# Head of a recurrent layer: x of block 6 asked for after block 5 has landed, second half of a weight unit after its first half

**Profile.** One profiled execution on the slowest core, in us unless ns is written; L12 is line 12 of the kernel. 1 busy time (PEld: TensorE's weight loads), 2 busy tenths in 40 slices (PEclk: granted clock), 3 DMA queues, 4 the chain that ended last, 5 costly groups with the idle time before them and its releaser, 6 DMA issues.

```text
span 722.3 us, 10838 instructions; the slowest of 8 cores (720.1 to 722.3 us)
## 1 busy us (share of the span) xinstructions
PE 694.2 (96%) x3816; PEld 368.9 (51%) x3816; DVE 518.3 (72%) x657; ACT 281.0 (39%) x445; POOL 109.6 (15%) x144
## 2 busy tenths in 40 slices
PE   1899999999999999999999999999999999999995
PEld 1447644456666666666665444444444444444444
DVE  6867589967777767777778679879454542259877
ACT  4956751043434434335223735431333332210650
POOL 1000101001010000101000000010102003958750
PEclk9999999999999999999999999999999999999998
DMA  8997194543864959567342943770766936958995
GB/s 248 195 214 166 29 212 85 85 117 71 221 129 106 195 129 224 128 143 148 86 117 88 309 172 117 180 127 1 115 113 102 169 94 136 170 94 170 235 227 186
DMA packets 24985, 105.66 MB, mean 146 GB/s; under 512 B 2658, under 2 KB 2786, under 8 KB 19426
## 3 DMA queue, kind: packets, MB, share of 16 engines
q0 software_dynamic: 14912, 50.34, 42.3%
q1 hardware_dynamic: 10016, 54.61, 23.2%
q10 hardware_dynamic: 4, 0.02, 0.0%
HBM read 138.51 MB, written 8.39 MB: 203 GB/s over the span
## 4 chain that ended last, share of the span: by engine, by line
PE 91%; DMA 5%; DVE 1%; issue 1%; DVEq 1%; POOL 0%; ACT 0%; SPq 0%; ACTq 0%; POOLq 0%
PE ps L515 35%; PE ps L527 15%; PE ps L613 13%; PE ps L553 13%; PE ps L382 6%; DMA wR<-wr 4%; PE ps L496 4%; PE ps L485 4%; DMA xs<-x 1%; PE ps L369 1%; DVE zt L1234 0%; POOL wR L1320 0%; DVE zr L1313 0%; DVE bst_end L1277 0%; DVE ps L1215 0%
## 5 line engine op out<-in xcount | busy, mean ns | idle before, releaser
L515 PE MATMUL ps<-mova,wR 128*128 128x384 f16 x768 | 127.4, 326 | 0.1
L515 PE MATMUL ps<-movb,wR 128*128 128x384 f16 x768 | 127.4, 326 | 0.0
L527 PE MATMUL ps<-wq,xn 128*128 128x512 bf16 x512 | 110.7, 379 | 0.0
L613 PE MATMUL ps<-wo,att 128*128 128x512 bf16 (+1 forms) x528 | 109.5, 369 | 0.0
L515 PEld LDWEIGHTS ps<-mova,wR 128*128 128x128 bf16 x768 | 75.1, 98 | 49.9 <-issue 0.4
L515 PEld LDWEIGHTS ps<-movb,wR 128*128 128x128 bf16 x768 | 75.2, 98 | 49.6
L527 PEld LDWEIGHTS ps<-wq,xn 128*128 128x128 f16 x512 | 50.1, 98 | 60.3
L613 PEld LDWEIGHTS ps<-wo,att 128*128 128x128 bf16 x528 | 51.7, 98 | 57.2
L1042 DVE TENSOR_TENSOR kv<-ps,ek 128x384 f32<-128x384 f32 x48 | 26.6, 557 | 52.3 <-PE ps L515 50.9
L762 ACT ACTIVATE ek<-ps,hb 128x128 f32<-128x128 f32 x16 | 5.9, 369 | 119.5 <-PE ps L515 119.5
L1174 DVE TENSOR_TENSOR att<-sg,att 128x512 bf16<-128x512 bf16 x32 | 14.6, 455 | 44.4 <-ACT sg L843 44.4
(11 more groups left out here) (157 smaller groups left out, 940.7 us busy)
## 6 DMA issues: line engine op xcount, KB each, us to landing
stg<-wf SPq DMA_DIRECT2D x32, 1024.0 KB, 8.4
xs<-x SPq DMA_DIRECT2D x9, 1024.0 KB, 9.9
wR<-wk POOLq DMA_DIRECT2D x16, 512.0 KB, 10.8
wR<-wv POOLq DMA_DIRECT2D x16, 512.0 KB, 10.7
wo<-wo POOLq DMA_DIRECT2D x16, 512.0 KB, 15.7
wR<-wr POOLq DMA_DIRECT2D x10, 512.0 KB, 11.6
wR<-wg POOLq DMA_DIRECT2D x8, 512.0 KB, 9.4
wS<-wg POOLq DMA_DIRECT2D x8, 512.0 KB, 8.7
```

The costliest lines, as they stand in the source:

```text
L515: p = e.matmul(ps[bank[t]][:, 0:384], k.unit[k.slot[(mat, u)]][:, ic, 128 * oc:128 * oc + 128], mov[:, ic, 384 * j:384 * j + 384], start=i ...
L527: return e.matmul(ps[bank[("f", s, tb)]][:, :], k.xn[:, ic, 130 + 128 * tb:258 + 128 * tb], k.wq[s % 2][ic // 4][:, ic % 4, :], start=ic = ...
L613: t = e.matmul(ps[bank[("o", tb, s)]][:, 0:n], k.att[:, ic, 128 * tb:128 * tb + 128], w, start=ic == 0, stop=ic == 15)
```

**Old kernel.**

| what | value |
|---|---|
| median of three runs | 723.64 us (723.51 to 724.02) |
| profiled execution, its own time | 723.83 us |
| its span on the slowest core | 722.3 us |
| spans of the eight cores | 720.1 to 722.3 us |
| PE (TensorE) busy | 694.2 us, 96% of the span |
| PE's share of the chain that ended last | 91% |
| DMA's share of that chain | 5% (4% `wR<-wr`, 1% `xs<-x`) |

**Reference program.**

```python
xn = _layernorm(x)                                  # x: (2, 4096, 2048)
prev = concat([xn[:, 1:2], xn[:, :-1]], axis=1); xx = prev - xn
r = (xn + xx * tm_r) @ Wr.T                         # all weights 2048 x 2048
k = (xn + xx * tm_k) @ Wk.T
v = (xn + xx * tm_v) @ Wv.T
g = sigmoid((xn + xx * tm_g) @ Wg.T)
w = exp(-exp(time_decay))
wkv = scan over t: out = (a + e^(u+k) v) / (b + e^(u+k)); a = w a + e^k v; b = w b + e^k
s = _layernorm((sigmoid(r) * wkv * g) @ Wo.T) * ln_g + ln_b
f = silu(xn @ ternary(weight).T + bias)
out = x + s * f
```

**Change tried.** Two waits are altered. GpSimd asks for the second half of unit 2 when the first half has landed, no longer when block 5 of x has. SyncE waits for block 5 to have landed before it asks for block 6.

```diff
@@ gpsimd_program
     feed("wr", 1)
     e.wait_ge(*k.loaded("wr", 1, 8))
     feed_half("wr", 2, 0)
-    e.wait_ge(*k.x_loaded(5))
+    e.wait_ge(*k.loaded("wr", 2, 0))
     feed_half("wr", 2, 1)
     e.wait_ge(*k.x_loaded(6))
     feed("wr", 3)
@@ sync_program
     load_x(5)
     e.wait_ge(k.xhm.sem, k.xhm[(2, 0)])
+    e.wait_ge(*k.x_loaded(5))
     load_x(6)
     e.wait_ge(*k.loaded("wr", 2, 0))
     e.wait_ge(k.xhm.sem, k.xhm[(3, 0)])
     load_x(7)
```

**Estimate beforehand.** TensorE was taken to run nearly without a gap from 43.5 us to the end. The 0.86 us gain can't be kept and the two delays overlap, so it loses about 0.8 us: 724.4 us, range 722.8 to 726.2 us.

**Effect.** Run time went up by 1.1%.

The changed kernel takes 731.75 us (median of four runs, 731.66 to 732.07), the kernel before 723.67 us in the same sets of runs: a ratio of 1.0108, 95% interval 1.0096 to 1.012. It is slower by 8.1 us. The ratios here are estimates over sets of runs and differ a little from the quotient of the two medians.

The account below looks back on a forecast made before the run.

Parts of the forecast that it names:

- The first half lands several microseconds earlier, and the 0.86 us wait goes: TensorE's wait until unit 2's first half lands at 43.5 us: 0.86 us idle, expected to go; all the change can give.
- Block 6 lands 0.3 to 1.9 us later and costs TensorE about that: At block 6's transposes: asked for at about 36.9 us, it lands at 43.7 to 45.3 us, with no slack seen.
- The second half, asked for at 39 to 41 us, beside block 7, takes 8 to 9 us and is up to 2 us late: Second half of unit 2: lands at 47 to 50 us, where TensorE took it at 47.94 us before.
- A wait costs its own length: TensorE after the waits: a shift of its work at about 50 us goes through to the end.
- The two delays overlap, so TensorE loses about 0.8 us; at best the 0.86 us is saved whole: In TensorE's order, block 6's and the second half's delays don't add: 724.4 us; if both transfers land sooner, 722.8 us.

**Why the prediction was wrong.**

The main cause: the second half of unit 2 takes 13.0 us to land, because the landing of the first half, which now releases it, releases blocks 7 and 8 of x, 2 MB, at the same moment. On the slowest core it lands at 53.0 us, TensorE stands for 5.85 us, and the granted clock then falls to 0.50. With blocks 7 and 8 held until the second half has landed, and nothing else changed, it lands in 5.4 us and the kernel takes 724.99 us, a ratio of 1.0007 to the kernel before, against 1.0108 for the change.

- *The first half lands several microseconds earlier, and the 0.86 us wait goes.* Right: it took 5.8 to 8.1 us on the eight cores of the changed kernel, against 11.77 us on the slowest core before, and TensorE ran into block 5's transposes without a stop on all of them.
- *Block 6 lands 0.3 to 1.9 us later and costs TensorE about that.* The delay came, the cost did not. Core by core block 6 landed 0.6 to 3.5 us later on six cores, and 0.3 and 0.9 us earlier on two, the slowest of the kernel before among them. But TensorE's longer wait for the second half came first, and behind it block 6's transposes went through without a stop on all eight cores. Block 6 landed at 41.2 to 42.5 us, sooner than the 43.7 to 45.3 us forecast. A late block 6 does cost in other kernels: with the second half asked for right behind the first, block 6 took 12.33 us on the slowest core and the kernel 730.64 us; with SyncE's wait alone it took 11.79 us and the kernel 729.16 us.
- *The second half, asked for at 39 to 41 us, beside block 7, takes 8 to 9 us and is up to 2 us late.* This is the step that failed. The moment was near (37.4 to 40.1 us) and the neighbour was named; the duration was mis-sized. It was 11.8 to 13.2 us, and TensorE waited 2.4 to 6.3 us. The 8 to 9 us stand in no row for half a unit; the nearest is the median of the requests for x, 8.4 us, and those had come under other conditions. Before, the second half stood in its queue behind the first and followed it without a gap. Now it comes to an empty queue beside a full one: no packet for 4.7 us on the slowest core, then half of the engines until it landed. The kernel before had a request in that position, and the prediction quotes its time: the first half, asked for on an empty queue while blocks 5 and 6 of x were under way, got no packet for 4.0 us and took 11.77 us. Nor did I see that block 8 follows block 7 at once.
- *A wait costs its own length.* The sum had no term for the clock, which fell behind the wait. On six of eight cores the stretch from the restart to the first 256-column product took 7.5 to 8.6 us; on the two that kept the clock, 5.72 us. That is 2.65 us of the 7.89 us on the slowest cores.
- *The two delays overlap, so TensorE loses about 0.8 us; at best the 0.86 us is saved whole.* The direction was right, the size off by ten; and the 0.8 us was not worked out from its terms, 0.3 to 1.9 us and up to 2 us. Neither wait is harmless by itself: GpSimd's alone gave 737.11 us, SyncE's alone 729.16 us, where the kernel before took 724.86 us beside them. Together they cost less than GpSimd's alone, since SyncE's lets the first half, and so the request behind it, come 3.5 us earlier.

The Trainium skill, page "DMA: Bandwidth & Descriptors", section "Rules for kernel authors", advises to issue a DMA early and to wait on its semaphore late. The runs agree for the one transfer: asked for right behind the first half, the second came in time on seven of eight cores and 0.22 us late on the eighth. The kernel still took 730.64 us, since block 6 of x then came late.

**What to carry to other kernels.**

A request made dependent on another's landing loses its place in the queue: price it by how such a request fares on an empty queue beside a full one, not by the median of those that stood in line. The trace before the change may hold such a request, as it did here in the first half. Before you move an event, list everything that waits for it; here the first half's landing set free both the request that was urgent and 2 MB that were not needed for another 20 us. If urgent transfers are to be put in order, hold back the ones that are not urgent.

**What the runs showed of the hardware.**

- A new request on an empty queue got no share of the engines for 3.2 to 5.7 us, over the cores of four kernels, when the other queue held two or more transfers: the second half beside blocks 6 to 8 (asked for at 40.05 us, no packet until 44 us, 4 in the microsecond after that), block 6 beside both halves (asked for at 35.58 us, none until 40 us), and in the kernel before the first half beside blocks 5 and 6 (asked for at 31.69 us, none until 35 us). With blocks 7 and 8 held, so that only the rest of block 6 was in the other queue, it waited 1.2 to 2.2 us. Once both queues moved in the changed kernel, they had 52.9% and 49.1% of the engines.
- The Trainium skill, page "DMA: Bandwidth & Descriptors", section "Queues, rings and completion order", says that each engine takes turns between its queues packet by packet. The even shares agree; the 4 us in which one queue had all of it do not follow from that sentence, and no run here shows where the new request stood meanwhile.
- Whether the clock fell was not settled by the length of the wait alone: in the changed kernel core 2 waited 3.26 us and kept it, core 7 waited 3.80 us and lost it, and with SyncE's wait alone a core lost it after 2.05 us. With 16 spare products ahead of the wait, one core kept it over 2.96 us and another lost it after 2.26 us.
